# Waits, stores and weight splits reordered, and the second tile's last sum moved, in a state-space, attention and expert kernel on eight cores

**Trace summary.** One profiled execution on the slowest core, in us unless ns is written; L12 is line 12 of the kernel. 1 busy time (PEld: TensorE's weight loads), 2 busy tenths in 40 slices (PEclk: granted clock), 3 DMA queues, 4 the chain that ended last, 5 costly groups with the idle time before them and its releaser, 6 DMA issues.

```text
span 175.9 us, 3666 instructions; the slowest of 8 cores (174.7 to 175.9 us)
## 1 busy us (share of the span) xinstructions
PE 150.3 (85%) x1358; PEld 99.1 (56%) x1358; DVE 135.6 (77%) x389; ACT 114.6 (65%) x261; POOL 55.4 (31%) x76
## 2 busy tenths in 40 slices
PE   0066959975999979999899999999999997899991
PEld 0013747765988639666456656476546753545750
DVE  2999999999589883999989896677656492357763
ACT  3089796997943248799598982489916497421460
POOL 2540298999130010068000190001700007101381
PEclk9999999998799999999999999999999999999996
DMA  5999993134422059920000000000000000000005
GB/s 86 297 281 332 332 317 115 34 63 91 72 44 56 17 207 264 380 108 0 0 4 0 0 0 4 0 2 2 4 0 0 0 4 0 0 0 0 4 0 179
DMA packets 9569, 14.50 MB, mean 82 GB/s; under 512 B 6928, under 2 KB 7440, under 8 KB 8528
## 3 DMA queue, kind: packets, MB, share of 16 engines
q1 hardware_dynamic: 9296, 14.01, 26.8%
q10 hardware_dynamic: 256, 0.26, 0.5%
HBM read 12.70 MB, written 1.57 MB: 81 GB/s over the span
## 4 chain that ended last, share of the span: by engine, by line
PE 43%; DVE 23%; ACT 15%; DMA 8%; POOL 4%; issue 4%; SPq 0%; DVEq 0%; ACTq 0%; POOLq 0%
PE four L624 14%; PE four L543 11%; PE four L524 5%; DMA H<-ssm_out 5%; ACT P L891 3%; ACT S L785 3%; DVE P L1155 2%; DVE oT L1113 2%; DMA ssm_out<-S 2%; PE four L596 2%; ACT w_arena L797 2%; PE four L711 2%; DVE qT L1134 2%; ACT cosine L773 1%; ACT cosine L771 1%
## 5 line engine op out<-in xcount | busy, mean ns | idle before, releaser
L543 PE MATMUL four<-xT,w_arena 128*128 128x384 f16 (+2 forms) x300 | 40.1, 294 | 0.3 <-DVE xT L1134 0.3
L543 PEld LDWEIGHTS four<-xT,w_arena 128*128 128x128 f16 x300 | 26.8, 98 | 12.7 <-DVE xT L1134 0.6
L624 PE MATMUL four<-wp_arena,oT 128*128 128x512 f16 x144 | 32.6, 379 | 1.5 <-POOL P L975 1.5
L972 POOL TENSOR_TENSOR P<-P,rec 128x512 f32<-128x512 f32 x8 | 9.2, 1150 | 68.0 <-DVE rec L1163 68.0
L891 ACT ACTIVATE P<-P,nmx,alpha 128x128 f32<-128x128 f32 (+1 forms) x48 | 23.8, 499 | 1.0 <-DVE nmx L1159 0.8
L624 PEld LDWEIGHTS four<-wp_arena,oT 128*128 128x128 f16 x144 | 13.9, 98 | 17.3 <-POOL P L975 1.7
L463 PE MATMUL four<-cosine,cp_re 64*64 64x64 f32 x192 | 14.9, 257 | 3.8 <-POOL cp_im L962 3.8
L463 PEld LDWEIGHTS four<-cosine,cp_re 64*64 64x64 f32 x192 | 13.3, 160 | 5.5 <-issue 3.2
L1119 DVE SCALAR_TENSOR_TENSOR w_arena<-w_arena,w_scale 128x1024 f16<-128x1024 f32 (+2 forms) x12 | 16.0, 1344 | 0.4 <-ACT w_arena L797 0.4
L1134 DVE SCALAR_TENSOR_TENSOR PT<-four,PT 128x512 f16<-128x512 f32 (+1 forms) x16 | 9.0, 617 | 8.9 <-ACT PT L827 8.9
L827 ACT ACTIVATE PT<-four 128x512 f16<-128x512 f32 (+1 forms) x16 | 7.6, 546 | 12.1 <-PE four L577 12.1
(11 more groups left out here) (179 smaller groups left out, 302.2 us busy)
## 6 DMA issues: line engine op xcount, KB each, us to landing
wp_arena<-in_wp SPq DMA_DIRECT2D x4, 1024.0 KB, 11.3
w_arena<-in_wq SPq DMA_DIRECT2D x3, 1280.0 KB, 21.1
w_arena<-in_wq SPq DMA_DIRECT2D x1, 2304.0 KB, 14.1
ssm_out<-S SPq DMA_DIRECT2D x10, 64.0 KB, 1.8
H<-ssm_out SPq DMA_DIRECT2D x4, 128.0 KB, 3.4
out<-z SPq DMA_DIRECT2D x2, 256.0 KB, 2.1
tab<-in_phase_constants SPq DMA_DIRECT2D x1, 384.0 KB, 6.5
par<-in_par SPq DMA_DIRECT2D x1, 336.0 KB, 5.0
```

The lines of the kernel that those rows point to most:

```text
L543: mm = pe.matmul(b[:, 0:cols.stop - cols.start], w_parts[:, row, l, k, :], xT[:, r, k, cols], start=(l + r + k == 0), stop=(l == 1 and k = ...
L624: mm = pe.matmul(acc[j][:, :], oT[:, l, h, j * P:(j + 1) * P], wp[:, g * QPG + h, r, :], start=(g == 0 and h == 0 and c == 0), stop=(g == ...
```

**Old kernel.**

| what | us |
|---|---|
| time before, median of 3 runs (lowest to highest) | 178.61 (177.88 to 180.29) |
| time of the profiled execution | 178.06 |
| its span, first to last instruction, slowest core | 175.9 |
| spans of the eight cores | 174.7 to 175.9 |
| TensorE busy (matmul) | 150.3 (85%) |
| VectorE busy | 135.6 (77%) |
| ScalarE busy | 114.6 (65%) |
| GpSimd busy | 55.4 (31%) |

**Computes.**

```python
# tokens: 16 x 192 state-space kernels of 64 modes, 512 long
C = B * C * (exp(dtA) - 1) / A
h = 2 * einsum('chn,hnl->chl', C, exp(dtA[:, :, None] * ell)).real
# attention: 4 groups of 4 query heads and one key/value head, D = 128
q, k, v = split(layernorm(h) @ weight_qkv.T)
attn = softmax(where(causal, q @ k.T * D ** -0.5, min))
h = h + (attn @ v) @ weight_proj.T
# experts: router of 64, the 8 best; each adds a bias row
y = layernorm(h)
scores = softmax(y @ router_weight.T + router_bias)
topk_w, topk_idx = top_k(scores, 8)
h = h + y * sum(topk_w) + einsum('tk,tkh->th', topk_w, expert_bias[topk_idx])
```

**Change tried.** It does the following.

- ScalarE: the first high weights move from behind the first store to behind the fourth; the third store moves ahead of the last sines; two high weights move behind the fifth store, and the sixth store ahead of the first two token copies.
- TensorE: the second Gram product moves behind the last state product; in group 0 the third tile's values move ahead of the third bound; in group 3 the wait for the second sequence's probabilities moves behind six output matmuls.
- VectorE: both rows of the first low weights are made ahead of the tokens' moments; the output factor and the centring of the router move from group 0 to group 1.
- In group 3 the row maxima, exponentials and reciprocals are handed over in two parts (four heads, then two).
- Tail: the second tile's share moves from GpSimd to VectorE, GpSimd scales and shifts the second tile, and VectorE adds the experts' product to that; ScalarE's pass over it goes.

```diff
+
+        def by_part(g, b2, part):
...
+            return 2 * g + b2 + 1 if g < NKV - 1 else 2 * g + 2 * b2 + part + 1
...
             def turn_probs(g, between=()):
                 for b2 in range(2):
-                    pe.wait_ge(probs, 2 * g + b2 + 1)
                     if b2 == 1:
                         for j, heads in between:
                             output_group(g - 1, j, heads)
+                    pe.wait_ge(probs, 2 * g + b2 + 1)
...
             pe.wait_ge(re_made, 1)
             bound(0)
             for n in range(NSUB):
-                if n == NSUB - 1:
-                    for c in (2, 3):
-                        pe.wait_ge(w_in[c], 16)
-                    pe.wait_ge(sin_made, NSUB)
-                    gram(gram_bank[1], row_blocks(row_end(1), row_end(NKV - 1))).then_inc(gram_full, 1)
                 ssm(n, range(BLK // 2))
                 if n + 3 < NSUB:
                     wrapped_phases(n + 3)
                 ssm(n, range(BLK // 2, BLK))
+            for c in (2, 3):
+                pe.wait_ge(w_in[c], 16)
+            pe.wait_ge(sin_made, NSUB)
+            gram(gram_bank[1], row_blocks(row_end(1), row_end(NKV - 1))).then_inc(gram_full, 1)
             xx(0)
             xx(1)
             pe.wait_ge(r_in, 48)
...
                         output_group(g - 1, TT - 1, range(QPG // 2))
                 turn_probs(g, [(TT - 1, range(QPG // 2, QPG))] if g == NKV - 1 else ())
                 if g == 0:
+                    values(2)
                     bound(2)
-                    values(2)
                 for t in range(BATCH):
                     attend(g, t)
                 if 0 < g < NKV - 1:
...
             square_second_rows()
             sine_values(3)
             store_sub(0)
-            high_weights(0)
             sine_values(4)
             store_sub(1)
+            store_sub(2)
             sine_values(5)
-            store_sub(2)
             store_sub(3)
-            for n in range(1, 5):
+            for n in range(3):
                 high_weights(n)
             store_sub(4)
+            high_weights(3)
+            high_weights(4)
             act.preload_act_table(ACT.Exp)
+            store_sub(5)
             for task in TASKS[0:2]:
                 high_part(task)
-            store_sub(5)
...
             high_parts(TASKS[2:INDEX[("S", 0, 0, 0)]])
             for g in range(NKV):
                 for b2 in range(2):
-                    act.wait_ge(neg_max, 2 * g + b2 + 1)
+                    act.wait_ge(neg_max, by_part(g, b2, 0))
                     for i in range(6):
+                        if i == QPG and g == NKV - 1:
+                            e.then_inc(exps, 1)
+                            act.wait_ge(neg_max, by_part(g, b2, 1))
                         t = P0[:, b2, i, :] if i < QPG else P1[:, i - QPG, b2, :]
...
-
-            def scale_second_experts():
-
-                act.wait_ge(eb_full, 2)
-                act.wait_ge(second_share, 1)
-                act.activation(acc[1][:, :], acc[1][:, :], ACT.Identity, scale=small[:, 3, 1:2],
-                               bias=small[:, 7, 1:2]).then_inc(scaled, 1)
             copy_h(0)
             copy_h(1)
...
             copy_weights(1)
             router_exps(2)
             copy_weights(2)
-            scale_second_experts()
             store_last(act, 1)
         @block.gpsimd
...
             def normalise(g):
                 for b2 in range(2):
-                    pool.wait_ge(recips, 2 * g + b2 + 1)
+                    pool.wait_ge(recips, by_part(g, b2, 0))
                     pool.tensor_tensor(P0[:, b2], P0[:, b2], rec[:, b2, 0:QPG].unsqueeze(2).broadcast_to([P, QPG, S0]), ALU.mult)
+                    if g == NKV - 1:
+                        pool.wait_ge(recips, by_part(g, b2, 1))
                     r1 = rec[:, b2, QPG:6].unsqueeze(2)
                     pool.tensor_tensor(P1[:, :, b2, 0:S0], P1[:, :, b2, 0:S0], r1.broadcast_to([P, 2, S0]), ALU.mult)
                     pool.tensor_tensor(P2[:, :, b2], P1[:, :, b2, S0:SEQ], r1.broadcast_to([P, 2, S1]), ALU.mult).then_inc(probs, 1)
...
+            def share_of_first():
+
+                s = [small[:, i, 0:1] for i in range(8)]
+                pool.wait_ge(picked, 1)
+                pool.wait_ge(inverted, 1)
                 own(pool.tensor_tensor(s[5], s[4], s[3], ALU.mult))
...
+                own(pool.tensor_tensor(s[5], s[5], rstd[:, 1, 1, 0:1], ALU.mult))
                 pool.tensor_scalar(s[6], s[5], 1.0, None, ALU.add, ALU.bypass)
...
+                return pool.tensor_scalar(s[7], mv[:, 1, 0, 0:1], s[5], -1.0, ALU.mult, ALU.mult)
...
-            own(share_of(0))
+            own(share_of_first())
             root(1, f_var, f_rstd, TT - 1)
             own(scale_and_shift(0))
-            share_of(1).then_inc(second_share, 1)
             pool.wait_ge(scaled, 1)
             pool.tensor_tensor(z[:, 0, :], z[:, 0, :], h2[:, 0, :], ALU.add).then_inc(first_made, 1)
+            pool.wait_ge(second_share, 1)
+            scale_and_shift(1).then_inc(second_added, 1)
             pool.wait_ge(last_share, 1)
             scale_and_shift(TT - 1).then_inc(last_added, 1)
...
                             o, s, m, c = P1[:, i, b2, :], b[:, i * SEQ:(i + 1) * SEQ], mask1, QPG + i
                         ins = dve.tensor_tensor_reduce(o, s, m, 1.0, -3e38, ALU.add, ALU.max, mx[:, b2, c:c + 1])
                     ins.then_inc(free, 1)
-                dve.wait_ge(free, INDEX[("S", g, b2, 1)] + 1)
-                a = min(g, 1)
-                dve.tensor_scalar(nmx[:, b2, :], mx[:, b2, :], minus_alpha[:, a:a + 1], None, ALU.mult, ALU.bypass).then_inc(neg_max, 1)
+                    if g == NKV - 1:
+                        heads = (slice(0, QPG), slice(QPG, 6))[r2]
+                        dve.wait_ge(free, INDEX[task] + 1)
+                        dve.tensor_scalar(nmx[:, b2, heads], mx[:, b2, heads], minus_alpha[:, 1:2], None,
+                                          ALU.mult, ALU.bypass).then_inc(neg_max, 1)
+                if g < NKV - 1:
+                    dve.wait_ge(free, INDEX[("S", g, b2, 1)] + 1)
+                    a = min(g, 1)
+                    dve.tensor_scalar(nmx[:, b2, :], mx[:, b2, :], minus_alpha[:, a:a + 1], None, ALU.mult, ALU.bypass).then_inc(neg_max, 1)
             def reciprocals(g, b2):
-                dve.wait_ge(exps, 2 * g + b2 + 1)
-                dve.reciprocal(rec[:, b2, :], sums[:, b2, :]).then_inc(recips, 1)
+                for part, heads in enumerate((slice(0, QPG), slice(QPG, 6)) if g == NKV - 1 else (slice(0, 6),)):
+                    dve.wait_ge(exps, by_part(g, b2, part))
+                    dve.reciprocal(rec[:, b2, heads], sums[:, b2, heads]).then_inc(recips, 1)
...
+            low_weights(0)
+
             def centre_tokens(j):
                 dve.wait_ge(x_rstd, j + 1)
                 centre(0, xn[:, j, :], H[:, j, :], j, xn_ready)
...
             for j in range(BATCH):
                 centre_tokens(j)
             norm(1)
-            low_weights(0, (0, 1))
             for task in TASKS[0:2]:
                 low_part(task)
-            low_weights(0, (1, 2))
             low_weights(1)
             low_weights(2)
             scale(1)
             low_weights(3)
+
+            def centre_router():
+
+                dve.wait_ge(router_summed, 1)
+                dve.scalar_tensor_tensor(out=rw_centred[:, :, :], in0=router_sum.unsqueeze(1).broadcast_to([P, KT, EXPERTS]),
+                                         scalar=-1.0 / HID, in1=rw[:, :, :], op0=ALU.mult, op1=ALU.add).then_inc(router_centred, 1)
             def low_parts(tasks_):
                 for task in tasks_:
...
                         norm(2)
                     if task == ("V", 2):
                         scale(2)
-                        output_factor()
-                        dve.wait_ge(router_summed, 1)
-                        dve.scalar_tensor_tensor(out=rw_centred[:, :, :], in0=router_sum.unsqueeze(1).broadcast_to([P, KT, EXPERTS]),
-                                                 scalar=-1.0 / HID, in1=rw[:, :, :], op0=ALU.mult, op1=ALU.add).then_inc(router_centred, 1)
                     if task in SPLIT_AFTER:
                         kind, n = SPLIT_AFTER[task]
                         low_weights(n) if kind == "rows" else low_output_weights(n)
...
                 if g == 0:
                     for n in (1, 3):
                         square_output_weights(n)
+                elif g == 1:
+                    output_factor()
+                    centre_router()
                 reciprocals(g, 1)
                 low_parts(TASKS[INDEX[("S", g, 1, 1)] + 1:INDEX[("D", g, 2 * BATCH - 1)] + 1])
...
-            def share_last():
-
-                s = [small[:, i, TT - 1:TT] for i in range(8)]
-                dve.wait_ge(inverted, TT)
-                dve.wait_ge(picked, TT)
-                stt(s[5], s[4], s[3], rstd[:, 1, 1, TT - 1:TT], ALU.mult, ALU.mult)
```

(42 more changed lines are left out.)

**Effect.** The edit saved 0.93% of the run time.

| what | before | after |
|---|---|---|
| median of 20 executions, us (lowest to highest) | 179.94 (177.88 to 194.95) | 177.74 (176.57 to 178.22) |
| ratio of after to before, 95% interval | | 0.9907 (0.9881 to 0.9932) |
| profiled execution, us | 178.06 | 177.39 |
| its span, slowest core | 175.9 | 175.5 |
| spans of its eight cores | 174.7 to 175.9 | 173.1 to 175.5 |

What follows compares the result with a forecast made beforehand. The prediction took TensorE to bound most of the kernel, with gains where it waits or works in a bad order. Its terms summed to minus 3.3 us, less 0.2 for new orders, giving 175.5 us; range 174.0 to 177.6.

Steps and rivals of the forecast that it cites:

- Group 3, minus 1.5 for six output matmuls moved into TensorE's wait: In group 3, six output matmuls of 1.47 us would fill TensorE's 1.51 us idle time ahead of them: minus 1.5 us.
- Group 3, minus 0.2 for the softmax handed over in two parts: In group 3, the split softmax would give only some 0.2 us more, as GpSimd's products follow without a pause.
- Group 0, minus 0.8 for values that no longer wait behind a bound and for the router's centring moved away: In group 0, values skip a 0.69 us wait and 0.42 us of VectorE work leaves the attention outputs' way: minus 0.8.
- The last tokens, minus 0.9 for a transpose that waited for them, plus 0.2 for the Gram product: Ahead of attention, sooner last tokens end a transpose's 0.90 us idling: minus 0.9; the Gram product may delay first transposes: plus 0.2.
- The third store in front of the last sines: Ahead of attention, with the Gram product it might delay first tokens over 3 us; with a longer tail, near 179.5 us.
- The tail, minus 0.1: In the tail, ScalarE's scaling goes, VectorE gains a share before the last pick and GpSimd a pass: minus 0.1 us.

**Why the prediction was half right.**

The forecast was 175.5 us, 3.1 us or 1.7% under the 178.61 then known, with a range of 174.0 to 177.6. The kernel went from 179.94 to 177.74 us, a ratio of 0.9907 (0.9881 to 0.9932): the direction was right, the gain about half by the ratio, and the time 0.14 us above the range. The main cause of the gain is in group 3: six output matmuls that stood behind a wait of TensorE for GpSimd now run inside it, which is worth 1.25 us on every core (7.38 to 6.14 us for that stretch with this move alone in the kernel before; 5.89 back to 7.14 with it alone undone in the changed kernel). Most of the shortfall is ahead of attention, in ScalarE's new order. The forecast gave that part a gain of 0.7 us; on the way to the first scores the median core lost 0.3. And ScalarE's third store, now ahead of the last sines, makes some core late, 1 us or more behind the median of the eight, in 18 of 20 executions. With this one line put back the slowest core's median fell from 175.8 to 174.95 us and the kernel took 176.85 us, a ratio of 0.9802 (0.9741 to 0.9863).

Point by point:

- **Group 3, minus 1.5 for six output matmuls moved into TensorE's wait.** The mechanism was right. The term was 0.25 us too large: the wait was 1.51 us, but after the six matmuls, with this move alone, TensorE still waited 0.22 us for GpSimd, and the measured gain is 1.25.
- **Group 3, minus 0.2 for the softmax handed over in two parts.** This failed. Behind the hand-over the split returned what was forecast, 0.25 us. But it adds 0.51 us to VectorE's maxima (3.31 to 3.82 us), which stand in front of 2.47 us of weight splits and of the first reciprocal, and this was put at nothing: it costs 0.49 us ahead of the transposes. With the softmax handed over whole in the changed kernel both stretches together took 12.81 us instead of 13.05.
- **Group 0, minus 0.8 for values that no longer wait behind a bound and for the router's centring moved away.** This held in size: 23.64 to 22.80 us on the median core from the first scores of group 0 to the end of group 1's. The centring now runs at 99.16 us on core 0, where TensorE did not wait for it. No run undid this part, so it rests on the two traces. TensorE had no wait from there to the end of group 3's scores, and the 47.9 us of that stretch stayed as they were and carried the gain through.
- **The last tokens, minus 0.9 for a transpose that waited for them, plus 0.2 for the Gram product.** This failed in two steps. The 0.90 us of idle time ahead of the third transpose was read on core 5, the slowest; on the other seven cores that transpose followed without a wait, so there was nothing to gain. And the sixth store, moved ahead of the first token copies on ScalarE, takes 1.21 us there, a cost that the prediction left out: the first projection starts at 52.77 us instead of 52.05 on the median core. The Gram product is not what costs this: with it put back, the first projections still started at 52.4 to 53.3 us on the four cores with the soonest ones. That the store does is read from the rows; no run moved it alone. From the first projection to the first scores 0.43 us came back, in the stretch where the low weights now come earlier and the last tokens are there; no run separates the two.
- **The third store in front of the last sines.** The prediction named this as a risk only together with others, put 3 us on it and nothing into its sum. It costs less, and on some cores only. ScalarE then waits for TensorE's third state product, which the store copies out, and this is late on cores whose matmuls ran slowly up to 36 us (eight of them took 1.46 us where a core in time took 0.82). On such a core the last sines start at 39.3 to 39.7 us, VectorE waits 1.7 us for them, and TensorE, partly idle in between (busy for 1.6 to 1.8 of the 4 us up to 48), makes the last state products at a granted clock of 0.50. That the line costs this time is shown by the run with it put back; that it does so in this way is read from the late cores' traces.
- **The tail, minus 0.1.** It was plus 0.2: the share on VectorE, ahead of the last pick, lengthens the way to the last expert product from 16.68 to 16.89 us, and ScalarE's pass had not been on that way.
- **The level.** The time before came from three executions and a trace without a late core (slowest 175.9 us). Over 20 executions it was 179.94 us, 1.3 us more. Where the spans of that kernel's executions are known, the slowest core's median was 178.3 us and the median core's 175.55. The higher level alone takes 177.74 out of a range that ended at 177.6: 0.9907 of the 178.61 then known would be 176.95 us, inside it. So the miss of the range by 0.14 us says less than the terms above.

What the moved Gram product brings is shown in the traces and only suggested in the times. In front of the last state products it let TensorE run dry ahead of the first transposes. In three traces with that order, four of 24 cores made the first projections at a granted clock of 0.50 and came about 3 us late; TensorE had been busy on them for 1.9 to 2.3 of the 4 us up to 52. One of them ended at 177.1 us where the median core ended at 174.2. With the product behind, no core of five traces had a low clock in the first projections, and the slowest core's median went from 178.2 to 177.45 us when this was moved alone, with a ratio of 0.9971 (0.9934 to 1.0008) that does not exclude zero. The Trainium skill, page "TensorE: Matmul & The Clock Gate", Part 1, says that this clock gate has two levels, 1.2 and 2.4 GHz, and that activity releases the lower one; the rows agree, as their stretches stand at 0.50 or 1.00 and the values between are stretches that hold both.

**What to carry to other kernels.**

On several cores the time is that of the slowest, so a wait in the trace of one core is a gain only if the others have it too: list the spans of all cores and compare the same mark on each before a wait enters the sum (here 0.90 us on one core of eight). Before an operation that waits for another engine is moved ahead of one that feeds the next stage, ask how late the other engine is on its worst core: here the store's order left the median core where it was (173.85 against 174.0 us) and moved the slowest by 0.85 us. Where a hand-over is split in two to start earlier, first ask whether the engine that hands over has other work behind it that the consumer also needs: here the split returned 0.25 us and cost 0.49.

**What the runs showed of the hardware that was not expected.**

- In the same program and the same execution, TensorE's granted clock fell to 0.50 at different places on different cores. Every core was slow from 23 to 27 us on, most up to 30 to 34 us and some up to 36 to 38. About half the cores had a second fall between 42 and 51 us, after a stretch in which TensorE was busy for 1.9 to 2.4 of 4 us (40 to 44 us); the others had been as idle and had none. With the Gram product in front, four of 24 cores had one at 52 to 60 us.
- What a fall cost depended on its place. One that had ended by 47.3 us left the core within about 1 us of the others. One that held to 50 or 51 us, in the last state products, made it 1 to 3 us late, and one in the first projections about 3. Being slow up to 36 or 37 us cost little in the kernel before (core 1: 175.4 us, the median core 175.15), and 1.4 to 1.8 us in the changed kernel, where ScalarE's last sines waited for TensorE and the last state products then ran at 0.50 too.
- A mean granted clock does not name a late core: in the changed kernel's trace core 2 had 0.974 and 175.5 us, core 3 0.973 and 173.5 us. Part of the reason is in the record: on core 2 the column reads 1.00 from 24 to 36 us, while eight matmuls took 1.46 us in that stretch, as on core 4 at 0.50, and not 0.82 as on core 3 at a full clock. The durations of one kind of matmul, compared between cores, are the safer reading.
